# The last matmul of a projection tile moves behind the second transposes, in front of the P times V burst

### What is the reference?

```python
def _L0_conv_ref(x, gamma, beta, w_qkv, b_qkv, w_proj, b_proj):   # 8 heads of 64 channels
    x_norm = group_norm(x, gamma, beta)                           # x: 8 x 512 x 32 x 32, f32
    qkv = jnp.einsum('bchw,oc->bohw', x_norm, w_qkv) + b_qkv[None, :, None, None]
    q, k, v = jnp.split(qkv, 3, axis=1)
    ...
    attn = jnp.einsum('bhcn,bhcm->bhnm', q, k) * hd ** (-0.5)
    attn = jax.nn.softmax(attn, axis=-1)
    out = jnp.einsum('bhnm,bhcm->bhcn', attn, v)
    ...
    proj = jnp.einsum('bchw,oc->bohw', out, w_proj) + b_proj[None, :, None, None]
    return x + proj
...
x = _L0_conv_ref(x, ...)
x = _L1_conv_ref(x, ...)   # the same form with one head of 512 channels
return x
```

### What was edited?

In a slot that has a projection tile and a burst, two of the tile's three matmuls stay between the two transposes, and the third goes behind the second transposes, directly in front of the burst; VectorE adds that tile to `y` after its copies of the second transposes. For pair 1, the last four matmuls of k's second half and of q's first half go from behind slots 1 and 3 to between the transposes of slots 2 and 4, which had nothing there. ScalarE and VectorE empty these halves a slot later.

```diff
@@ def slot_fills
             d = PAIR_SLOTS * (p + 1) - 2 + n + (2 if p == PAIRS - 2 and n >= KT else 0)
-            between[d].append(Fill("o", p, n // KT, n % KT, 0, 3, 1 - d % 2 if p < PAIRS - 2 else 1))
+            bank = 1 - d % 2 if p < PAIRS - 2 else 1
+            cut = 3 if pv_of(d) is None else 2
+            between[d].append(Fill("o", p, n // KT, n % KT, 0, cut, bank))
+            if cut < 3:
+                behind[d].append(Fill("o", p, n // KT, n % KT, cut, 3, bank))
...
-            behind[d].append(Fill(kind, p, h, 0, first, 3 * KT, 1))
+            late = KT if p == 1 and n in (1, 2) else 0
+            behind[d].append(Fill(kind, p, h, 0, first, 3 * KT - late, 1))
+            if late:
+                between[d + 1].append(Fill(kind, p, h, 0, 3 * KT - late, 3 * KT, 1))
...
@@ TensorE, def fill
-                    if f.c == 0:
+                    if f.c == 0 and f.lo == 0:
...
-                                    [[o_of[f.p % 2][l][:, cols] for l in range(2)]])
+                                    [[o_of[f.p % 2][l][:, cols] for l in range(2)]], part=range(f.lo, f.hi))
...
@@ ScalarE
-                    for f in BEHIND[d - 1] if d > 0 else ():
-                        if f.kind in "kq":
+                    for f in BETWEEN[d - 1] + BEHIND[d - 1] if d > 0 else ():
+                        if f.kind in "kq" and ends(f):
                             fill_hi(b, f)
...
@@ VectorE, def attention0
-                    for f in behind(b, d - 1) if d > 0 else ():
-                        fill_out(b, f)
+                    for f in BETWEEN[d - 1] + behind(b, d - 1) if d > 0 else ():
+                        if f.kind != "o" and ends(f):
+                            fill_out(b, f)
...
                     for f in BETWEEN[d]:
-                        if f.kind == "o":
-                            if f == FIRST_TILE:
-                                dve.wait_ge(y_in, b * 16 + 16)
+                        if f.kind == "o" and ends(f):
                             fill_out(b, f)
                     p_out(b * T_BATCH + 2 * d + 1, 2 * d + 1)
+                    for f in BEHIND[d]:
+                        if f.kind == "o":
+                            fill_out(b, f)
```

More of the change, by code:

```diff
@@ L152 @@
 USES = [bank_uses(b) for b in range(B)]
-FIRST_TILE = next(f for at in BETWEEN for f in at if f.kind == "o")
 POSTS = 6
@@ L1183, in fill_out @@
                 if f.kind == "o":
+                    if (f.p, f.h, f.c) == (0, 0, 0):
+                        dve.wait_ge(y_in, b * 16 + 16)
                     dve.wait_ge(o_ready[k], n + 1)
```

### Where does the old version spend its time?

One profiled execution on the slowest core, in us unless ns is written; L12 is line 12 of the kernel. 1 busy time (PEld: TensorE's weight loads), 2 busy tenths in 40 slices (PEclk: granted clock), 3 DMA queues, 4 the chain that ended last, 5 costly groups with the idle time before them and its releaser, 6 DMA issues.

```text
span 3305.3 us, 49240 instructions
## 1 busy us (share of the span) xinstructions
PE 3260.2 (99%) x20136; PEld 2540.4 (77%) x20136; DVE 1889.9 (57%) x2752; ACT 1330.7 (40%) x2251; POOL 586.9 (18%) x651
## 2 busy tenths in 40 slices
PE   8999999999999999999999999999999999999989
PEld 6777887778877788777887778777787778877768
DVE  4466446664466635666356653566536674466643
ACT  1455225552255522554235532455224562245521
POOL 0134002240022300223002320023101340012300
PEclk8999999999999999999999999999999999999989
DMA  9122112131122212223022130221302212121110
GB/s 336 41 59 81 74 52 83 56 113 39 67 74 74 87 42 93 52 71 122 7 96 68 58 112 13 90 71 58 109 19 100 65 52 105 45 77 39 27 51 32
DMA packets 87469, 240.60 MB, mean 73 GB/s; under 512 B 26832, under 2 KB 37328, under 8 KB 77008
## 3 DMA queue, kind: packets, MB, share of 16 engines
q1 hardware_dynamic: 87248, 237.46, 21.9%
HBM read 205.68 MB, written 29.66 MB: 71 GB/s over the span
## 4 chain that ended last, share of the span: by engine, by line
PE 93%; issue 3%; DVE 1%; ACT 1%; DMA 1%; POOL 0%; POOLq 0%; SPq 0%; DVEq 0%; ACTq 0%
PE ops L596 22%; PE tps L684 15%; PE sps L640 14%; PE ops L698 14%; PE sps L672 12%; PE sps L596 8%; PE tps L596 3%; PE sps L610 2%; PE sps L737 1%; PE sps L582 1%; DVE pt L1169 1%; PE tps L575 1%; DMA wv_place<-wv_split 1%; ACT p_even L915 0%; ACT pr L907 0%
## 5 line engine op out<-in xcount | busy, mean ns | idle before, releaser
L1153 DVE TENSOR_REDUCE nmax<-sps 128x1 f32<-128x1024 f32 x512 | 603.1, 1220 | 404.6 <-PE sps L672 395.1
L907 ACT ACTIVATE pr<-sps,nmax 128x1024 f32<-128x1024 f32 x576 | 639.2, 1118 | 339.1 <-DVE nmax L1360 298.2
L684 PEld LDWEIGHTS tps<-idn,pr 128*128 128x128 f32 x4608 | 516.1, 141 | 153.4 <-issue 114.8
L684 PE MATMUL tps<-idn,pr 128*128 128x128 f32 x4608 | 613.9, 276 | 13.9 <-ACT p_even L915 8.2
L1432 POOL TENSOR_TENSOR ob<-osum,rb 64x256 fp32r<-64x256 f32 x240 | 205.3, 856 | 2312.6 <-ACT osum L931 2303.6
L672 PE MATMUL sps<-kq 64*128 64x512 f32 x3072 | 425.1, 408 | 5.0 <-ACT pr L907 3.8
L672 PEld LDWEIGHTS sps<-kq 64*128 64x128 f32 x3072 | 270.3, 184 | 140.0 <-issue 95.3
L596 PE MATMUL sps<-kq,xn 128*128 128x512 f32 x1536 | 362.7, 393 | 0.0
L596 PEld LDWEIGHTS sps<-kq,xn 128*128 128x128 f32 x1536 | 284.8, 188 | 57.3
L596 PE MATMUL ops<-xn,wqk 128*128 128x512 f32 x1152 | 296.6, 402 | 0.0
L596 PE MATMUL ops<-pt,v 128*128 128x256 f32 (+1 forms) x1536 | 271.3, 337 | 0.0
(11 more groups left out here) (126 smaller groups left out, 3590.6 us busy)
## 6 DMA issues: line engine op xcount, KB each, us to landing
rb<-inverse_sums SPq DMA_DIRECT2D x144, 256.0 KB, 3.8
pt<-m_split SPq DMA_DIRECT2D x16, 2048.0 KB, 7.8
wqk<-wqk_split SPq DMA_DIRECT2D x31, 1024.0 KB, 4.8
y<-in_x SPq DMA_DIRECT2D x8, 2048.0 KB, 7.9
out_x<-y SPq DMA_DIRECT2D x64, 256.0 KB, 2.1
wp<-wp_split SPq DMA_DIRECT2D x30, 512.0 KB, 4.6
trow<-in_x SPq DMA_DIRECT2D x28, 512.0 KB, 4.0
xa<-in_x SPq DMA_DIRECT2D x7, 2048.0 KB, 7.8
```

What stands on the lines that cost most here:

```text
L684: last = nc.tensor.transpose(tps[h][:, j * P:(j + 1) * P], pr[:, i % 2, (4 * h + j) * P:(4 * h + j + 1) * P], idn[:])
L907: nc.scalar.activation(pr[:, i % 2, :], sps[unit[0]][:], ACT.Exp, bias=nmax[:, i % 4:i % 4 + 1], accum_out=rsum[:, i // GRP % 2, col:col + ...
L1153: op.tensor_reduce(out=nmax[:, i % 4:i % 4 + 1], in_=src[:], axis=AX.X, op=ALU.max, negate=True).then_inc(maxed, 1)
```

### How fast was the old version?

| | |
|---|---|
| median of three executions | 3311.9 us |
| profiled execution, its span | 3307.47 us, 3305.3 us |
| granted TensorE clock, mean share | 0.993 |
| TensorE busy | 3260.2 us (99%) |
| VectorE, ScalarE busy | 1889.9 us (57%), 1330.7 us (40%) |
| transposes waiting for ScalarE's copies, all batches | 8.2 us in 24 waits and 2.7 us in 8 |
| ScalarE, an exponential of 128x1024 | 1118 ns |
| ScalarE, a copy of 128x512 out of PSUM | 595 ns |

### Faster or slower?

New time over old: 1.003, so close to no change.

| | before | after |
|---|---|---|
| median | 3309.85 us (8 runs, 3304.84 to 3312.49) | 3319.15 us (8 runs, 3315.08 to 3323.69) |
| ratio, 95% interval | | 1.003 (1.0021 to 1.0039) |
| profiled execution, its span | 3307.47 us, 3305.3 us | 3323.69 us, 3321.5 us |
| TensorE busy | 3260.2 us | 3273.5 us |

The change makes the kernel 9.3 us slower, with an interval of about 7 to 13 us. The two profiled executions lie further apart than the medians: before the first slot's transposes, which the change does not touch, the profiled one after is already 6.1 us later (111.76 against 105.68 us), with a mean granted clock of 0.85 of full speed in its first 101 us against 0.90 (a mean between the clock's two levels, 1.2 and 2.4 GHz).

What follows compares the result with a forecast made beforehand. TensorE bounds the kernel, busy 3260.2 of 3305.3 us. In 120 slots 1.44 + 0.79 + 0.42 = 2.65 us, plus 0.03 after a wait, against 2.59 meant 7 to 11 us slower: 3319.5 us, range 3305 to 3327.

Steps and rivals of the forecast that it cites:

- The terms of the sum: Slots with tile and burst, first transposes to burst: 1.44 + 0.79 + 0.42 = 2.65 us, with 0.03 more after a wait.
- by much: Slots with tile and burst: the second eight transposes may not start much earlier, only at 1.44 us after the first.
- the main term: Slots with tile and burst: second transposes start 1.44 us after the first, as where nothing between left a 0.34 us wait.
- 0.42 us for one projection matmul in front of a burst: Behind the second transposes: one matmul before the burst costs 2.93 less eleven of 0.228 us, a 0.2 us gap included.
- The 0.03 us that the prediction added after a wait: Slots with tile and burst: 0.03 us more after a wait, making the slot 0.06 to 0.09 us longer.
- Pair 1's halves were put at nothing: Slots 1 to 4: moving four matmuls would save 0.49 us in 16 places, 8 us, but ScalarE limits it; counted as nothing.
- 0.45 us back from each: Pair 1's shortened slots: scores wait for ScalarE until about 4.2 us after the first transposes, so only about 0.45 us returns.
- The way it could have ended faster: A single matmul hides the burst's first weight load, removing a 0.2 us gap 120 times, and pair 1 gives 8: about 3290 us.

### Why was the prediction right?

The forecast was 3319.5 us with a loss of 7 to 11 us; 3319.15 us were measured, 9.3 us over the kernel before (ratio 1.003, 1.0021 to 1.0039). That the two times lie 0.35 us apart is partly luck: the forecast stood 7.6 us above the 3311.9 us then known for the kernel before, and that median came out at 3309.85 over eight runs. The terms of the sum, which follow, are what was right.

**The main cause.** In the 120 slots that have a projection tile and a burst, the matmul that left the middle gave back less than its time there and costs more than its time behind the transposes, and ScalarE's copy is why. The second unit's transposes write the PSUM tiles that ScalarE must first copy out, and that copy lets them start no sooner than about 1.44 us after the first unit's transposes: so they did with nothing, with one matmul and with two in between. With three matmuls in between they started at 1.63 us, so a matmul of 0.228 us taken out gave back 0.19 (the prediction's words were that they may not start earlier "by much", but its sum counted this 0.19). Behind the transposes the same matmul costs 0.27 (0.82 + 0.41 us from the second transposes to the burst against 0.96). The slot grew from 2.59 to 2.67 us up to the burst, and 120 times 0.08 is 9.6 us. Shown three ways. With the tile's matmul alone moved the kernel was 8.1 us slower. With ScalarE's first copy cut to a quarter of its columns the same move cost 0.1 us by the medians, and 2.0 by the traces (one of each kernel, from slot 1 of the first image to the last burst of the last), where it cost 10.0 with the full copy. The second transposes then started at 1.39 us, the moved matmul 0.80 later and the burst 0.40 after that. So of the 0.08 us the copy makes 0.05 by the later start and 0.02 by the weights that are no longer loaded ahead; the last 0.01 is near what the rows resolve. With two matmuls moved the second transposes still started at 1.43 us, and the kernel was 33.8 us slower.

**The floor was read from slots without a tile.** There the second transposes had waited 0.34 us for ScalarE and started at 1.44 us. In the slots with a tile no wait was listed before the change, because TensorE was ready only at 1.63 us. A wait that costs nothing yet is visible in the slots where less work stands in front of it; that reading gave the main term before any run.

**The burst's start is not covered by the matmul in front of it.** The prediction took 0.42 us for one projection matmul in front of a burst, from a place at the end of the attention where twelve stand there; 0.41 was measured. It read the 0.18 us beyond a further matmul's 0.228 as a gap that the burst has behind the transposes as well (its first matmul 0.96 us after their start, where a projection matmul follows after 0.79). The rows split it otherwise: the tile's three matmuls stood 0.78 us in front of the second transposes (1117.59 to 1118.37), which is 0.32 for one by itself (less two of 0.228), so an estimated 0.09 of the 0.18 comes with a group of these matmuls whatever follows, and 0.09 with the burst. The forecast is untouched by this, since the row it used holds both. In the trace the burst's first weight load begins together with its first matmul in both kernels (1119.33 before, 1129.27 after), and the loads had nothing to do for 0.17 and 0.24 us ahead of it. The Trainium skill says, on the page "TensorEngine Tiling (Array Packing)" under Key Properties, that a change of tiling mode drains TensorE; the burst works on tiles of 64 columns and its neighbours do not, and the loads' idle time of 0.17 to 0.24 us agrees with that. No run here separated it from other causes, such as the burst's own waits on semaphores.

**Loads ahead of a wait.** The 0.03 us that the prediction added after a wait is there: the lone matmul follows the second transposes after 0.82 us instead of 0.79. Before, the second transposes' first weights were loaded 0.22 us early, under the tile's third matmul; now the load waits for the copy and begins 0.03 us before the transposes. With the shortened copy it was 0.22 us early again, and the matmul followed after 0.80.

**Pair 1's halves were put at nothing, and cost about 1 us.** Four matmuls left the end of slots 1 and 3 and went under the wait of slots 2 and 4. Those slots lost their 0.34 us of waiting, but the scores behind the shortened slots then waited 0.53 us for ScalarE's exponential, 16 times. Slots 1 and 2 took 13.95 us together, 13.88 before: about 1 us in all, which the intervals of the times do not resolve (by one trace of each, the slots took 10.9 us longer with the whole change and 10.0 with the tile alone). The prediction counted the copies and exponentials as ScalarE's limit for a shortened slot and expected 0.45 us back from each against 0.42 lost in the slot behind it. The shortened slot gave 0.33 (5.92 us against 6.25; the scores started 4.34 us after its first transposes, where the prediction had 4.2), and the slot behind it grew by 0.40 (8.03 against 7.63).

**The way it could have ended faster** was that a single matmul hides the burst's first weight load, and that pair 1's slots save 8 us. Neither came: the load still starts with the burst's first matmul, and pair 1's slots cost 0.07 us each time.

### What carries over to other kernels?

Before taking work out from between a producer and the step that reuses its buffer, look for a place where less work stands there already: the wait seen in it is the floor that the shortened stretch meets. Once the stretch has met that floor, work moved out of it and behind the next step is paid for in full, here 0.23 us for the second matmul. What one kind of matmul costs in front of another is best read from a row that has that very pair; here such a row existed, and it gave the measured 0.41 us to within 0.01.

### What did the runs show of the hardware?

A stall of TensorE can be missing from the list of waits. With a single matmul between the transposes, the row of the second eight shows no idle time, though they start 0.58 us after that matmul; with the shortened copy they started 0.54 us after the first of two, and so would need about 0.31 after one (less 0.228). The weight loads' row shows the gap, 0.39 us, but names no engine for it. Starts in the timeline, compared between kernels, show it.

What stands before the first slot's transposes took 6.1 us longer in the profiled execution after the change (111.76 against 105.68 us), at a mean granted clock of 0.85 against 0.90 in the first 101 us; a comparison of two single spans (16.2 us apart) would have overstated a change of 9.3 us. The change is not what did it: the kernel with two matmuls moved reached its first transposes after 105.60 us, at 0.90, and the kernel with only the copy shortened after 111.36 us, at 0.85. Timed from slot 1 of the first image to the last burst of the last, where the clock is full (1.00 from 113 to 200 us and from 200 to 3200 us in both traces), the two kernels took 3022.87 us (113.17 to 3136.04) and 3033.72 us (119.01 to 3152.73), 10.9 us apart, near the 10.7 us that the rows give (120 times 0.08 and 16 times 0.07).
